# Layer normalisation with tokens on partitions in a transformer megakernel

### Which function is being tuned?

```python
x = x + _L0_attn_ref(_layernorm(x, axis=-1), ...)   # 16 heads, softmax attention over 4096 tokens
x = x + _L0_ffn_ref(_layernorm(x, axis=-1), ...)    # 2 routed experts and a shared one, 256 -> 1024 -> 256
x = x + _L1_attn_ref(_layernorm(x, axis=-1), ...)   # linear attention, inner layernorm with gain and offset, gate
x = x + _L1_ffn_ref(_layernorm(x, axis=-1), ...)    # 64 small experts (top 8) and 2 shared ones

def _layernorm(x, axis=-1, eps=1e-05):
    m = jnp.mean(x, axis=axis, keepdims=True)
    v = jnp.var(x, axis=axis, keepdims=True)
    return (x - m) / jnp.sqrt(v + eps)
```

### What does the change do?

`TokenNorm` takes the place of `LayerNorm`. Tokens lie on the partitions, four tiles of 128 to a block. VectorE takes the statistics of each token (`bn_stats`, `bn_aggr`) and normalises with one scalar pair per partition; eight TensorE transposes then turn the normalised block to feature-major, and the high and low parts are cut from PSUM. Scratch tensors and residual adds become token-major (X2, X3; X0T is gone, the input is read again). The projections before a residual (`ffn0`, `out1`) give token rows, the other results are turned by transposes before the add, and the bias additions to the residual in `ffn0` and `out1` go to GpSimd. In `qkv0` the queries and keys get four PSUM banks; in `out1` each product with the key-value matrix covers one 128-feature half, as the centring of that matrix in `kv1` is gone, and the low part of the queries is cut on GpSimd.

```diff
...
-class LayerNorm:
...
+    def __init__(self, name, nc, sb, sem, K, turn_ps, slots=1):
+        self.nc, self.ident, self.turn_ps = nc, K["ident"], turn_ps
+        self.stats = sb(f"{name}_stats", [P, TT, 6], F32)
+        self.mv = sb(f"{name}_mv", [P, TT, 2], F32)
+        self.rstd = sb(f"{name}_rstd", [P, TT], F32)
+        self.xn = sb(f"{name}_xn", [P, TT, D], F32)
         self.cut = [[sb(f"{name}_{p}{s}", [P, KC, TB], F32R) for p in ("hi", "lo")] for s in range(slots)]
+        self.counted, self.averaged, self.std_ready, self.rstd_ready, self.normed, self.turned, \
+            self.hi_ready, self.lo_ready, self.passed = (
+                sem(f"{name}_{s}") for s in ("counted", "averaged", "std", "rstd", "normed", "turned", "hi", "lo",
+                                             "passed"))
+    def vector_stats(self, dve, i, x):
+        for t in range(TT):
+            self.nc.vector.bn_stats(self.stats[:, t, :], x[:, t, :]).then_inc(self.counted, 1)
+        dve.wait_ge(self.counted, count((i + 1) * TT))
+        alone(dve, self.passed)
+        for t in range(TT):
+            self.nc.vector.bn_aggr(self.mv[:, t, :], self.stats[:, t, :]).then_inc(self.averaged, 1)
+    def scalar_std(self, act, i, eps):
+        act.wait_ge(self.averaged, count((i + 1) * TT))
+        self.nc.scalar.activation(self.rstd[:, :], self.mv[:, :, 1], ACT.Sqrt,
+                                  bias=eps[:, 0:1]).then_inc(self.std_ready, 1)
+    def vector_normalize(self, dve, i, x):
+        dve.wait_ge(self.std_ready, count(i + 1))
+        self.nc.vector.reciprocal(self.rstd[:, :], self.rstd[:, :]).then_inc(self.rstd_ready, 1)
+        dve.wait_ge(self.turned, count(i))
+        dve.wait_ge(self.rstd_ready, count(i + 1))
+        for t in range(TT):
+            ins = self.nc.vector.tensor_scalar(self.xn[:, t, :], x[:, t, :], self.mv[:, t, 0:1],
+                                               self.rstd[:, t:t + 1], ALU.subtract, ALU.mult)
+        ins.then_inc(self.normed, 1)
+    def tensor_turn(self, pe, i):
+        pe.wait_ge(self.lo_ready, count(i))
+        pe.wait_ge(self.normed, count(i + 1))
         for k in range(KC):
+            for t in range(TT):
+                mm = self.nc.tensor.transpose(self.turn_ps[:, k, t * P:(t + 1) * P],
+                                              self.xn[:, t, k * P:(k + 1) * P], self.ident[:, :])
+        mm.then_inc(self.turned, 1)
+    def scalar_hi(self, act, i, slot=0):
+        act.wait_ge(self.turned, count(i + 1))
+        self.nc.scalar.copy(self.cut[slot][0][:, :, :], self.turn_ps[:, :, :]).then_inc(self.hi_ready, 1)
     def vector_lo(self, dve, i, slot=0):
         dve.wait_ge(self.hi_ready, count(i + 1))
         hi, lo = self.cut[slot]
+        self.nc.vector.tensor_tensor(lo[:, :, :], self.turn_ps[:, :, :], hi[:, :, :].bitcast(F32),
                                      ALU.subtract).then_inc(self.lo_ready, 1)
+def token_major(ap):
+    return ap.rearrange("(t p) n -> p t n", p=P)
+def by_token(ps):
+    return ps[:, :, :].rearrange("p k n -> p (k n)").rearrange("p (t f) -> p t f", f=D)
...
-                def store_xT(j):
-                    sp.wait_ge(xT_ready, count(j + 1))
-                    sp.dma_start(feature_major(d["X0T"])[:, :, ds(j, TB)], xT[:, :, :]).then_inc(xT_stored, 16)
...
-                    pe.wait_ge(low_ready, count(i * 4 + max(c - 1, 0)))
-                    project3(nc, qk_ps[:, c % 2, :], (K["wt_hi"], K["wt_lo"]), ln.cut[slot],
+                    pe.wait_ge(low_ready, count(i * 4 + (c + 1)))
+                    project3(nc, qk_ps[:, c, :], (K["wt_hi"], K["wt_lo"]), ln.cut[slot],
                              slice(wq + c * P, wq + (c + 1) * P)).then_inc(qk_done, 1)
...
+                    for c in range(4):
+                        queries_keys(i, slot, c)
                     values(i, slot, 0)
                     if following:
-                        ln.tensor_spread(pe, i + 1)
+                        ln.tensor_turn(pe, i + 1)
                     values(i, slot, 1)
-                    if following == 2:
-                        turn(i + 2, half + 1, slot)
-                turn(0, 0, 0)
-                ln.tensor_mean(pe, 0)
-                ln.tensor_var(pe, 0)
-                turn(1, 0, 1)
-                ln.tensor_spread(pe, 0)
...
                     if following:
-                        ln.vector_centre(dve, i + 1)
+                        dve.wait_ge(x_loaded[1 - slot], count((half + slot) * 16 + 16))
+                        ln.vector_stats(dve, i + 1, x_tok[1 - slot])
                     low(i, slot, 1)
                     low(i, slot, 2)
                     if following:
-                        ln.vector_reciprocal(dve, i + 1)
+                        ln.vector_normalize(dve, i + 1, x_tok[1 - slot])
                     low(i, slot, 3)
-                    if following:
-                        ln.vector_scale(dve, i + 1)
                     values(i, 0)
                     if following:
                         ln.vector_lo(dve, i + 1, 1 - slot)
                     values(i, 1)
...
+            def _(pool):
+                with pool.Fori(0, NB // 2) as half:
+                    for slot in range(2):
+                        pool.wait_ge(x_loaded[slot], count((half + 1) * 16))
+                        alone(pool, pool_passed)
+                        nc.gpsimd.tensor_tensor(x[slot][:, :, :], x[slot][:, :, :],
+                                                bo.unsqueeze(1).to_broadcast([P, TT, D]), ALU.add
+                                                ).then_inc(x0_ready, 1)
...
+                        for t in range(TT):
+                            for k in range(KC):
+                                mm = product3(nc, front_tok[:, t, :], [v[:, k, t * P:(t + 1) * P] for v in ln.cut[slot]],
+                                              [K[w][:, k, wo:wo + D] for w in ("wt_hi", "wt_lo")],
+                                              k == 0, k == KC - 1)
                         mm.then_inc(proj_done, 1)
...
+                def turn_y(j):
+                    pe.wait_ge(y_ready, count((j + 1) * KC))
+                    for t in range(TT):
+                        for k in range(KC):
+                            mm = nc.tensor.transpose(front_tok[:, t, k * P:(k + 1) * P], y[:, k, t * P:(t + 1) * P],
+                                                     K["ident"][:, :])
+                    mm.then_inc(y_turned, 1)
...
+                        if c == 3 and not first(i):
+                            turn_y(i - 1)
                         if following:
-                            front(i + 1, 1 - slot, {9: "projection", 12: "mean", 16: "variance", 20: "spread",
-                                                             25: "gate"}.get(c))
-                for part in ("projection", "mean", "variance", "spread"):
...
+                def finish(j, slot):
+                    dve.wait_ge(y_turned, count(j + 1))
+                    nc.vector.tensor_tensor(x[slot][:, :, :], front_tok, x[slot][:, :, :],
+                                            ALU.add).then_inc(x2_ready, 1)
...
+                                            ALU.add).then_inc(y_ready, 1)
...
                     if following:
-                        ln.tensor_spread(pe, i + 1)
+                        ln.tensor_turn(pe, i + 1)
                     for pair in range(TT // 2):
...
+                        dve.wait_ge(x_loaded[1 - slot], count((half + slot) * 16 + 16))
+                        ln.vector_stats(dve, i + 1, x2[1 - slot])
                     dve.wait_ge(gh_hi_ready, count(i + 1))
                     nc.vector.tensor_tensor(gh[1][:, :], gh_full[:, :], gh[0][:, :].bitcast(F32),
                                             ALU.subtract).then_inc(gh_lo_ready, 1)
                     if following:
-                        ln.vector_reciprocal(dve, i + 1)
-                        ln.vector_scale(dve, i + 1)
+                        ln.vector_normalize(dve, i + 1, x2[1 - slot])
+                        ln.vector_lo(dve, i + 1, 1 - slot)
                     values(i, 0)
-                    if following:
-                        ln.vector_lo(dve, i + 1, 1 - slot)
...
+                def q_rest(i):
+                    for s in SLOTS:
+                        pool.wait_ge(q_hi[s], count(i + 1))
+                        nc.gpsimd.tensor_tensor(q[s][1][:, :, :], R["Q1"][:, :, ds(i * 2 + s, TB)],
+                                                q[s][0][:, :, :].bitcast(F32), ALU.subtract).then_inc(q_lo[s], 1)
+                def add_bias(i):
+                    for s in SLOTS:
+                        pool.wait_ge(x_loaded[s], count((i + 1) * 16))
+                        nc.gpsimd.tensor_tensor(x2[s][:, :, :], x2[s][:, :, :],
+                                                bias.unsqueeze(1).to_broadcast([P, TT, D]), ALU.add
+                                                ).then_inc(x_biased[s], 1)
...
```

(138 more changed lines are left out.)

418 lines of the change are left out of this document (134 added, 284 removed).

### What does the profiler show before the change?

One profiled execution on the slowest core, in us unless ns is written; L12 is line 12 of the kernel. 1 busy time (PEld: TensorE's weight loads), 2 busy tenths in 40 slices (PEclk: granted clock), 3 DMA queues, 4 the chain that ended last, 5 costly groups with the idle time before them and its releaser, 6 DMA issues. The chain is left out here.

```text
span 4704.8 us, 108333 instructions
## 1 busy us (share of the span) xinstructions
PE 4447.2 (95%) x36787; PEld 2714.8 (58%) x36787; DVE 3534.6 (75%) x3673; ACT 3123.8 (66%) x5610; POOL 853.4 (18%) x1747
## 2 busy tenths in 40 slices
PE   6599999999999999999999969999987699999999
PEld 5344444444444444444444437777866578888887
DVE  4499999999999999999999966555444564545554
ACT  3168888888888888888888855444455454444444
POOL 4311122122111222111211210000000022222222
PEclk8789999999999999999999989999998799999999
DMA  4410110100100101002111130010010422222222
GB/s 160 138 29 13 24 19 13 30 14 13 30 13 18 26 13 30 13 13 66 40 40 40 40 104 27 19 36 27 5 41 27 150 81 87 83 80 86 86 86 87
DMA packets 225729, 229.03 MB, mean 49 GB/s; under 512 B 129665, under 2 KB 169265, under 8 KB 224193
## 3 DMA queue, kind: packets, MB, share of 16 engines
q1 hardware_dynamic: 183936, 146.41, 12.5%
q0 software_dynamic: 41344, 76.61, 5.3%
HBM read 174.41 MB, written 64.55 MB: 51 GB/s over the span
## 5 line engine op out<-in xcount | busy, mean ns | idle before, releaser
L882 DVE TENSOR_REDUCE PM<-A 128x2 f32<-128x1024 f32 x2092 | 2455.3, 1220 | 127.0 <-PE A L771 93.4
L859 ACT ACTIVATE PR<-SB 128x512 f32<-128x512 f32 x4100 | 2121.8, 602 | 374.1 <-PE SB L784 354.5
L804 PE MATMUL PV<-PR,VH 128*32 128x256 f32 x16384 | 1298.5, 387 | 8.1 <-issue 8.1
L771 PE MATMUL A<-QST,KA 48*128 48x512 f32 x4184 | 1196.3, 476 | 59.9 <-DMA QF<-QFD 33.9
L804 PEld LDWEIGHTS PV<-PR,VH 128*32 128x32 f32 x16384 | 434.1, 110 | 562.9 <-issue 374.2
L771 PEld LDWEIGHTS A<-QST,KA 48*128 48x128 f32 x4184 | 430.1, 187 | 521.1 <-issue 413.1
L784 PE MATMUL SB<-KST,QST 50*128 50x512 f32 x3075 | 689.0, 411 | 0.4 <-issue 0.3
L784 PEld LDWEIGHTS SB<-KST,QST 50*128 50x128 f32 x3075 | 388.4, 187 | 205.9 <-ACT PR L859 201.4
L792 PE MATMUL SB<-KF,QF 99*32 99x512 bf16 x4100 | 417.3, 385 | 1.2 <-ACT PR L859 1.2
L2095 DVE TENSOR_TENSOR m_h_lo<-m_h,m_h_hi 128x512 fp32r<-128x512 f32 x320 | 221.2, 691 | 257.3 <-ACT m_h_hi L1990 257.3
L1984 ACT ACTIVATE m_h<-m_h,constants 128x512 f32<-128x512 f32 x320 | 212.4, 664 | 222.4 <-PE m_h L69 220.6
(11 more groups left out here) (296 smaller groups left out, 5515.6 us busy)
## 6 DMA issues: line engine op xcount, KB each, us to landing
m_shares<-CW POOLq DMA_DIRECT2D x512, 128.0 KB, 2.8
QST<-QS SPq DMA_DIRECT2D x54, 256.0 KB, 8.8
KST<-KS SPq DMA_DIRECT2D x402, 32.0 KB, 1.8
QS<-parts SPq DMA_DIRECT2D x16, 512.0 KB, 3.7
KS<-parts SPq DMA_DIRECT2D x16, 512.0 KB, 2.8
m_x<-X3T SPq DMA_DIRECT2D x16, 512.0 KB, 3.9
moe_w_lo<-W SPq DMA_DIRECT2D x16, 512.0 KB, 10.0
KF<-KFD SPq DMA_DIRECT2D x402, 16.0 KB, 1.7
```

The source lines that it names most:

```text
L771: return nc.tensor.matmul(A[:, u % 2 * 2 + e, :], keys, QST[rows, slot, j * TB:(j + 1) * TB], start=True, stop=True)
L804: mm = nc.tensor.matmul(PV[at:at + 2 * HD, 0:HB], VH[:, slot, e, c, :], PR[:, (2 * c + e) % P_SLOTS, b * HB:(b + 1) * HB], start=(c == 0), ...
L859: nc.scalar.activation(PR[:, v % P_SLOTS, :], SB[:, s_bank(v), :], ACT.Exp, scale=SCALE).then_inc(s_free, 1)
L882: nc.vector.tensor_reduce(PM[:, par, :, i, j:j + 1], A[:, u % 2 * 2:u % 2 * 2 + 2, :], AX.X, ALU.max).then_inc(a_free, 1)
```

### How fast was the old version?

| what | value |
|---|---|
| time, median of three | 4705.39 us |
| profiled execution, its span | 4704.8 us |
| busy: PE, PEld, DVE, ACT, POOL | 95%, 58%, 75%, 66%, 18% |
| chain that ended last, from 3712 us to the end | PE 18% of the span, DMA, DVE, ACT, issue 1% each |
| 80 to 120 us (`qkv0`) | PE busy 35.15 of 40 us, granted clock 0.88, DMA share 0.60 |
| 3600 to 3650 us (`out1`) | PE busy 30.69 of 50 us, granted clock 0.77, ACT 27.48, DVE 25.32 |
| mean of one product with `ones` (L143) | 946 ns in `qkv0`, 714 in `qkv1`, 655 in `moe`, 595 in `ffn0` |
| product onto `att_ps_slot`, 512 columns | 432 ns, 96 of them in 4 rounds of two blocks |
| product onto `v_ps`, 256 columns | 290 ns |

### What happened to the run time?

The kernel now needs 1.8% less time.

The kernel after takes 4620.89 us (median of four runs, 4619.14 to 4627.79), the kernel before on the same chip 4705.02 us (4700.58 to 4717.93). The ratio is 0.9823 with a 95% interval of 0.9806 to 0.984: 84 us or 1.8% faster. The profiled execution after has a span of 4626.2 us, 78.6 us less than before; it is the slowest of the four.

A forecast was written before the change was run, and what follows sets the result against it. TensorE was taken to bound `ffn0` and `moe`, and nearly `qkv1`. Stage gains of 18, 11, 18, 15 and 0 us sum to 62, less some given back: 55 us less, 4650 us, 8 chances in 10 for 4612 to 4695 us.

The forecast's parts named there:

- `moe`: 2.3 us a block: In `moe`, normalisation products leave TensorE and eight transposes replace them: 2.3 us a block gained, about 18 us in eight blocks.
- `ffn0`: 1.4 us a block: In `ffn0`, eight more transposes for the residual leave a gain of 1.4 us a block, 11 us; projection products counted as equal.
- `qkv1`: 2.3 us a block: In `qkv1`, close to bound by TensorE, normalisation products leaving its queue gain 2.3 us a block, 18 us.
- `qkv0`: at most 25, with gaps 15: In `qkv0`, transposes were there already; 3.18 us a block leaves, at most 25 us, counted as 15 for TensorE's gaps.
- `out1`: shorter chain pays for more products: In `out1`, which waits more than it multiplies, the shorter chain pays for products doubling in number: zero.
- attention untouched: The attention, over half of the span, is untouched by the change; no gain counted.
- given back by statistics and first blocks: VectorE's statistics and the waits of the first blocks give back some of the 62 us, leaving 55 us.
- The rival of 4740 us: Doubled products in `out1` and `ffn0` cost some 50 us, late VectorE statistics in `ffn0` and `moe` about 48; slower by over 0.5%: 0.08.

### Why the forecast of 4650 us lay 29 us too high

The main cause of the measured gain: the statistics of the normalisation left TensorE's queue, in stages whose end TensorE sets, and VectorE did them in time that it had. By the stages of the two traces 95.6 us were gained outside `out1`, and 17.0 lost in it. Of the 95.6, about 41 are the length of products that no longer stand in TensorE's queue (13.9 in `moe`, 8.5 in `ffn0`, 11.0 in `qkv1`, 7.5 in `qkv0`); about 22 are waits and a lower clock that the old normalisation had brought to `qkv0`; 21 lie ahead of the first products of `qkv0`, `ffn0` and `moe` that follow a normalisation, which come sooner; 8.1 lie in the attention, and 3.8 in `kv1` and at the ends of stages.

With unread products of the old length put back at the same places, the kernel took 4715.6 us, 1.002 of before; a block of `moe`, where TensorE has no gaps, grew by the 3.1 us that were put in (120.8 against 117.6). That this is the whole time of before is partly chance: 18.9 us of it lie in the attention, which was not touched, the new transposes were still in the queue, and the four stages gave back other amounts than they had gained. It is also partly luck that the forecast came within 29 us: `qkv0` gave 24 us more than was counted and `out1` 17 us less.

| step of the forecast | forecast, us | measured, us |
|---|---|---|
| `moe`: 2.3 us a block | -18 | -21.1 |
| `ffn0`: 1.4 us a block | -11 | -15.2 |
| `qkv1`: 2.3 us a block | -18 | -11.0 |
| `qkv0`: at most 25, with gaps 15 | -15 | -39.1 |
| `out1`: shorter chain pays for more products | 0 | +17.0 |
| attention untouched | 0 | -8.1 |
| given back by statistics and first blocks | +7 | not seen |
| `kv1` (not in the forecast) | | -1.1 |

- **`moe` and `ffn0`: the mechanism held, and in `moe` the size per block.** A block of `moe` came down from 119.96 to 117.64 us, one of `ffn0` on the mean of six from 74.65 to 73.59: 2.3 and 1.1 us, with TensorE busy 119.11 of 120 and 99.94 of 100 us after the change. Why `ffn0` fell 0.3 us a block short stays open. The totals of the two stages are larger than that, as part of them lies ahead of the first products: from the first product of the experts to the last, `moe` gained 13.9 us and `ffn0` 8.5. Putting the products back cost `moe` 19.1 us.
- **The statistics gave nothing back.** A block's four `bn_stats` take VectorE 1.43 us and the four `bn_aggr` 0.38 us in `out1`, about the same elsewhere, and TensorE did not wait for the normalised block in `ffn0` and `moe`, other than for the first. The first blocks gained instead: from the start of the stage to the first product of the experts `ffn0` took 34.0 us (39.1 before) and `moe` 13.6 (19.7 before). The first values of `qkv0` came 9.8 us earlier, and with the old normalisation put back in this stage alone they came at 57.7 us again (58.3 before, 48.5 after).
- **`qkv1`: mis-sized, 11 us and not 18.** The forecast counted eight blocks. From its first queries to its last keys the stage held mean and variance of six (2.29 us a block) and the spread of seven (0.89, about what the eight transposes take now): some 14 us. The rest stood ahead of the first queries. TensorE's busy time fell by 11.9 us (109.16 to 97.28): the granted clock went from 0.97 to 0.95, which over the stage is worth the other 2 us (an estimate from these figures). TensorE's idle time grew by 0.9 us (3.3 to 4.2).
- **`qkv0`: the step that failed most, in our favour.** "At most 25" took the length of the products at full clock as the ceiling. The stage gained 39.1 us: 9.8 to the first values and 29.3 in the seven blocks behind it. Runs take it apart. With unread products of the same length put back these blocks took 94.3 us (86.8 without them, 116.1 before), as over half of the products fell into waits: the length alone is worth 7.5 us. The other 21.8 are 11.6 us of busy time and 10.2 us of idle time of TensorE, which the old normalisation had at about the same length of products. With the old normalisation put back in this stage alone it took 35 us longer (38 without the store of the turned input). So most of the difference is not the length but what the old way did to the queue: its chain of mean, subtraction, square, variance and spread delivered the normalised block late (18.4 us of waits for its low part over eight blocks, 9.6 in the kernel after and also with the unread products), and the clock was 0.92, and 0.90 in the kernel before, where the kernel after and the one with unread products have 1.00. The figure for that stood in the profile before: a product with `ones` took 946 ns in `qkv0` and 595 in `ffn0`. It was not used. The store of the turned input that went with the old way is no part of it: without the store the time was 4675.69 us, with it 4675.25. Nor are the four banks: with two of them the kernel took 4618.83 us.
- **`out1`: failed, 17 us the other way, and not by narrow products.** Products of 128 columns follow each other every 0.11 us there, those of 256 every 0.12 and those of 512 every 0.23 at full clock, so 24 products of 128 columns take about as long (2.7 us) as 12 of 512. Of the 17 us, 13.6 are idle time of TensorE (44.5 us before, 58.0 after). The loss came by two things on VectorE that the forecast did not look at: the residual add of a round, 2.3 us, stood in front of the next normalisation, and the bias addition that had gone to GpSimd stretched VectorE's subtraction from 1222 to 2115 ns. With the add moved behind the normalisation `out1` took 115.3 us (115.0 before) and the kernel 4604.59 us; with the bias added to one feature of 256 it took 121.6 us and the kernel 4611.87. So the zero of the forecast would have held with another order on VectorE.
- **The attention: unchanged in the source, but not in time.** It took 2615.7 us before and 2607.6 after. Across the builds it lies at 2600 to 2608 us where `qkv0` has the new normalisation, at 2614 to 2616 where it has the old one, and at 2626 in the one with unread products, so it goes with the arrangement of `qkv0` in a way that was not found; TensorE's stalls without a releaser at its products with the values differ alike (8.1 us before, 4.3 after, 17.1 with unread products). These stalls are part of the difference, not all of it; why one build has more of them stays open. So about 8 of the 84 us, and 19 of those that the unread products took back, aren't explained by the normalisation.
- **The rival of 4740 us** needed doubled products that take longer in all, and gaps from late statistics. A product of 128 columns does take nearly as long as one of 256 (0.11 and 0.12 us), but the doubled ones took about the time of the 512 columns that they replaced, and the gaps did not show in `ffn0` and `moe`.

### What carries over to other kernels?

Where an engine is busy for a whole stage, work that moves to a half-idle engine is worth about its length, and can be counted from rows; where the engine has gaps, look at what the old work made it wait for and at the clock in that stage, as both can be worth more than the length. Count the first block of a stage by itself: its chain of waits stands alone in front of everything else, and here three of them came to 21 us. Before you move additions to GpSimd or to another place in VectorE's order, ask which operation of the next round now stands behind them, and which of VectorE's operations will run at the same time. A stage that got slower inside a faster kernel is worth one run of its own: moving one add was worth 16 us.

### What did the runs show of the hardware?

**VectorE and GpSimd on two operands in SBUF.** The same subtraction of 128x1024 took 2115 ns on average beside GpSimd's addition and 1222 ns without it. The average hides two kinds, as the view of this line in the kernel after shows (duration in ns, least, median and greatest):

```profile
L1679 DVE TENSOR_TENSOR ln_slot_lo<-scaled_slot,ln_slot_hi x8: 1211/2115/3020, 3552.3 to 3638.4; 128x1024 fp32r<-128x1024 f32 x8
```

In each round the first of two takes 3.02 us, the second 1.2. In the round from 3596 us on the first began at 3607.56 us, and GpSimd's addition, which had begun at 3604.45, ended at 3609.50; from there to 3610.58, the end of the first, is about the length of one undisturbed. So the subtraction was not slowed all along, it looks to have stood until the addition was done. The Trainium skill, "SBUF — State Buffer", section "SBUF: two separate sides", says that a VectorE operation with two SBUF inputs and a GpSimd operation that reads SBUF take a shared pair of ports as an exclusive lock for the whole instruction, and that the other is blocked meanwhile. The trace agrees, with 3020 and 1211 ns for the same instruction, which reads both of its operands from SBUF.

**The clock in `qkv0`.** The timeline of TensorE in one block of the kernel before (start us, us, then in brackets the idle time and its releaser):

```profile
112.96 0.50 PE L67 MATMUL qk_ps<-ln_hi,wt_hi 128*128 128x512 f32 x1 [1.88 <-DVE ln_lo L184]
...
113.52 0.40 PE L69 MATMUL qk_ps<-ln_hi,wt_lo 128*128 128x512 f32 x1
...
114.10 0.63 PE L68 MATMUL qk_ps<-ln_lo,wt_hi 128*128 128x512 f32 x1
...
114.95 3.03 PE L143 MATMUL ln_ps<-xT,ones 128*128 128x512 f32 x4
...
118.05 0.40 PE L68 MATMUL qk_ps<-ln_lo,wt_hi 128*128 128x512 f32 x1
```

After an idle time of 1.88 us the first products of 512 columns still took 0.40 us, those from 114.10 us on 0.63, and from 118.05 us on 0.40 again: the lower of the two clock levels (1.2 GHz, the other is 2.4) came after the gap, with TensorE busy, and fell on the products of the mean (L143). The length of the gap alone does not decide it: in another block of the kernel before a gap of 1.79 us was followed by the lower clock (a line of the timeline, then the window behind it, whose last three figures are the clock, the DMA share and GB/s),

```profile
147.02 0.50 PE L67 MATMUL qk_ps<-ln_hi,wt_hi 128*128 128x512 f32 x1 [1.79 <-DVE ln_lo L184]
...
148.00:151.00 3.00, 3.00 (x6) 1.66 (x6) 0.75 (x1) 0.69 (x1) 1.28 (x2) 0.50 0.13 46
```

while in the kernel after one of 1.89 us left it at 1.00:

```profile
98.28 1.09 PE L167 MATMUL turn_ps<-ident,ln_xn 128*128 128x128 f32 x8 [1.89 <-DVE ln_xn L157]
...
98.30:111.00 12.70, 10.02 (x58) 8.50 (x59) 9.17 (x21) 3.96 (x6) 9.13 (x13) 1.00 0.79 277
```

In the kernel before the gap comes straight behind eight transposes, in the kernel after ahead of them. Whether that matters was not tried, and the cause stays open.

**A stall without a releaser.** Three windows of the attention in the kernel before, one behind the other:

```profile
585.00:593.00 8.00, 8.00 (x90) 3.67 (x88) 7.94 (x7) 6.92 (x14) 3.46 (x4) 1.00 0.98 116
593.00:596.00 3.00, 0.31 (x4) 0.00 (x0) 1.41 (x2) 0.85 (x2) 0.00 (x0) 0.85 0.54 92
596.00:600.00 4.00, 4.00 (x23) 2.04 (x23) 0.88 (x1) 1.06 (x2) 0.00 (x0) 0.50 0.02 4
```

TensorE was busy throughout with the DMA engines 98% busy, then stood for 2.7 us with nothing in the trace to release it, and worked at half clock for the next 4 us. Such stalls took 8.1 us in this kernel, 4.3 us in the kernel after and 17.1 us with the unread products. That the DMA traffic causes them is a guess that no run tried. The transfers of the kernel before from 592.5 to 596 us also have a packet of the queue that loads instructions (packets, MB, their share of the time of the 16 DMA engines):

```profile
q8 instruction: 1, 0.02, 2.8%
```

So instructions that came late are a second guess, and as untried.
